# A graph-attention loop rearranged: own edges and x1 ahead of it, scaled identities as the moving operand, division at the output

**Trace summary.** How to read it: one execution, slowest core, us unless ns; L and a number is a source line. 1 busy time by engine, 2 the same in 40 slices (tenths; PEclk the granted TensorE clock), 3 DMA queues, 4 the chain that set the end, 5 groups by cost and what they waited for, 6 DMA issues and landing times.

```text
span 609.4 us, 6448 instructions
## 1 busy us (share of the span) xinstructions
PE 466.6 (77%) x1956; PEld 287.1 (47%) x1956; DVE 337.4 (55%) x1227; ACT 240.2 (39%) x703; POOL 181.3 (30%) x191
## 2 busy tenths in 40 slices
PE   3999797997997397069889777748528999978961
PEld 1455453544554397069633377634213345444451
DVE  4027244562454956741959933560098978757530
ACT  3025528254262412421400010114138888766830
POOL 4100000000000502163003357746488853542011
PEclk9999899997999699569979968967759899999996
DMA  9992000000000000002000011245635644420000
GB/s 336 392 418 86 0 2 0 0 1 0 0 1 0 1 2 1 1 5 59 0 1 1 17 45 52 73 122 181 209 100 137 174 132 113 113 78 17 10 9 14
DMA packets 22165, 44.20 MB, mean 73 GB/s; under 512 B 5001, under 2 KB 12218, under 8 KB 22000
## 3 DMA queue, kind: packets, MB, share of 16 engines
q0 software_dynamic: 6912, 19.11, 11.3%
q1 hardware_dynamic: 15216, 24.65, 11.0%
HBM read 41.64 MB, written 6.62 MB: 79 GB/s over the span
## 4 chain that ended last, share of the span: by engine, by line
PE 38%; DVE 23%; ACT 16%; POOL 10%; issue 7%; DMA 4%; POOLq 0%; DVEq 0%; ACTq 0%
PE PS L326 15%; ACT A L750 6%; PE PS L1410 5%; POOL XG L1319 4%; DVE I L1024 3%; DVE V L1023 3%; POOL A L1361 2%; PE PS L336 2%; ACT JUNK L598 2%; PE PS L353 2%; ACT JUNK L529 2%; PE PS L1533 2%; PE PS L344 2%; DVE UH L1158 2%; PE PS L1594 2%
## 5 line engine op out<-in xcount | busy, mean ns | idle before, releaser
L326 PE MATMUL PS<-AT,UH 128*128 128x512 f32 (+1 forms) x330 | 137.6, 562 | 10.5 <-DVE UH L484 10.5
L326 PEld LDWEIGHTS PS<-AT,UH 128*128 128x128 f32 x330 | 64.8, 200 | 72.2 <-issue 64.0
L1410 PE MATMUL PS<-XG,AT 128*128 128x129 f32 (+1 forms) x484 | 60.2, 286 | 31.8 <-DVE XG L947 22.0
L1361 POOL DMA_INDIRECT A<-tab,IGS x56 | 69.2, 1236 | 48.4 <-ACT A L750 27.7
L1410 PEld LDWEIGHTS PS<-XG,AT 128*128 128x128 f32 x484 | 59.3, 202 | 32.2 <-issue 22.2
L750 ACT ACTIVATE A<-A,EW 128x128 f32<-128x128 f32 x224 | 69.3, 390 | 13.1 <-DVE EW L1099 11.8
L1594 PE MATMUL PS<-A,ident 128*128 128x512 f32 x134 | 68.0, 628 | 7.9 <-ACT A L750 7.4
L374 DVE SCALAR_TENSOR_TENSOR R<-R 128x512 f32<-128x512 f32 (+1 forms) x30 | 18.8, 629 | 88.5 <-ACT R L367 88.5
L1279 POOL TENSOR_TENSOR st<-st,mhalf 128x11 f32<-128x11 f32 (+2 forms) x5 | 7.7, 1541 | 182.4 <-DVE st L817 181.3
L1133 DVE SCALAR_TENSOR_TENSOR UH<-UH,WR 128x128 f32<-128x128 f32 x224 | 49.4, 289 | 0.0
L1594 PEld LDWEIGHTS PS<-A,ident 128*128 128x128 f32 x134 | 23.9, 195 | 46.2 <-ACT A L750 29.2
(11 more groups left out here) (246 smaller groups left out, 764.8 us busy)
## 6 DMA issues: line engine op xcount, KB each, us to landing
A<-in_adj SPq DMA_DIRECT2D x11, 704.0 KB, 16.1
AT<-in_adjT SPq DMA_DIRECT2D x4, 1024.0 KB, 11.1
AT<-in_adjT SPq DMA_DIRECT2D x4, 768.0 KB, 13.5
tab<-AT SPq DMA_DIRECT2D x11, 258.0 KB, 4.1
WR<-in_late SPq DMA_DIRECT2D x1, 1600.0 KB, 23.2
tab<-UH SPq DMA_DIRECT2D x4, 256.0 KB, 2.7
A<-tab,IGS POOLq DMA_INDIRECT x56, 4.0
X<-in_x SPq DMA_DIRECT2D x1, 704.0 KB, 4.1
```

What stands on the lines that cost most here:

```text
L326: last = nc.tensor.matmul(bank(3 * kind + c, hi - lo), src[:, j, :], AT[:, j, lo:hi], start=(j == 0), stop=(j == NT - 1))
L1361: pool.indirect_dma_start(GB[u % NG][:, k, :], None, TAB3[:, :], bass.IndirectOffsetOnAxis(ap=IGS[:, T, k0 + k - 1:k0 + k], axis=0), bound ...
L1410: last = nc.tensor.matmul(bank(t % 6, n), AT[:, j, t * P:(t + 1) * P], src[:, j, 0:n], start=(j == 0), stop=(j == NT - 1))
```

**Timings so far.**

- time, median of 3 runs: 611.72 us (609.91 to 612.02)
- profiled execution, its own time: 611.33 us
- its span: 609.4 us
- busy, share of the span: TensorE 77%, VectorE 55%, ScalarE 39%, GpSimd 30%
- VectorE, ScalarE, TensorE busy between 480 and 490 us: 8.76, 8.56 and 9.00 us of 10, granted clock 1.00
- the same between 580 and 590 us: 3.58, 3.15 and 7.03 us of 10, granted clock 1.00

**Reference program.**

```python
def head(x, S, w1, w2, a, Wlin):
    x1 = x @ w1
    x2 = x @ w2
    E = leaky_relu(x1[:, None, :] + x2[None, :, :], 0.01)
    s = jnp.tanh((E @ a) / 8.0) * 8.0
    s = jnp.exp(s) * S
    s = s / jnp.sum(s, axis=-1, keepdims=True)
    return leaky_relu(s @ x @ Wlin.T, 0.01)
h = relu(layernorm(x))
out = x + concat([head(h, adj, w1[i], w2[i], a[i], Wlin[i]) for i in range(4)]) @ w
```

**Modification.**

- The x2 products start after two of the three chunks of h have been transposed, and the buffer for x2 rows holds all 11 tiles.
- All own rows, x1 and the own edges' scores, tanh and exp are made for the 11 tiles ahead of the loop. The sum x1 + x2 of the own edge adds one product to the bank that x1 was copied from, where two products were made anew.
- The loop has only the 56 gathered slots, cut into 18 units in place of 20. The own edge comes into the numerator as an extra blend when its tile ends.
- A blend no longer scales neighbours' features: it scales the identity by the weight (one diagonal matrix for each head), and TensorE multiplies the gathered rows (stationary) by it. The sum comes out transposed, so the four transposes of a tile go. Gather buffers come free when TensorE has used them, not when ScalarE has.
- The numerator is not divided. Each head's part of the output goes to its own columns of a bank, and VectorE adds the four to x, each times its reciprocal denominator.
- ScalarE does the tanh and exp of unit u before the blends of unit u-1.

```diff
-SLOTS = [c + 1 for c in CAP]
-PARTS = {16: (4, 4, 4, 4), 8: (4, 4), 7: (4, 3), 6: (3, 3), 5: (3, 2), 4: (4,), 3: (3,)}
-UNIT = [(T, sum(PARTS[SLOTS[T]][:i]), n) for T in range(NT) for i, n in enumerate(PARTS[SLOTS[T]])]
+PARTS = {15: (4, 4, 4, 3), 7: (4, 3), 6: (3, 3), 5: (3, 2), 4: (4,), 3: (3,), 2: (2,)}
+UNIT = [(T, sum(PARTS[CAP[T]][:i]), n) for T in range(NT) for i, n in enumerate(PARTS[CAP[T]])]
...
-DEN_AT, DIVIDE, TRANSPOSE, LINEAR, FINAL = 2, 3, 4, 5, 6
-DRAINED = UNITS - 1 + FINAL + 1
+DEN_AT, AGG, LINEAR, LEAKY, FINAL, OUT, SCATTER = 2, 2, 3, 5, 5, 6, 10
+DRAINED = UNITS - 1 + OUT + 1
...
+            act_own_rows(0)
+            for t in range(NT):
+                if t + 1 < NT:
+                    act_own_rows(t + 1)
+                act_x1(t)
+            act.wait_ge(self_score, 1)
+            alink(nc.scalar.activation(SELFS[:, :, :], SELFS[:, :, :], ACT.Tanh, scale=0.125))
+            nc.scalar.activation(SELFS[:, :, :], SELFS[:, :, :], ACT.Exp, scale=8.0).then_inc(self_exp, 1)
+
+            def act_aggregated(t, src):
+                if t >= 2:
+                    act.wait_ge(lin_done, t - 1)
+                nc.scalar.activation(AGT[t % 2], bank(src), ACT.Copy).then_inc(numT_evac, 1)
...
                 def end_steps(u):
-                    if ended(u, TRANSPOSE) is not None:
-                        act_transposed(ended(u, TRANSPOSE))
+                    T = ended(u, AGG)
+                    if T is not None:
+                        act.wait_ge(eg_used, blends_before(FINISH[T] + 1))
+                        act_aggregated(T, 4 + T % 2)
                     if ended(u, LINEAR) is not None:
                         act_linear(ended(u, LINEAR))
 
-                def setup_steps(u):
-                    if begins(u, 2) is not None:
-                        act_x1(begins(u, 2))
-                    if begins(u, 3) is not None:
-                        act_own_rows(begins(u, 3))
+                def diagonal(at, weights):
+
+                    if at >= NE:
+                        act.wait_ge(eg_used, at - NE + 1)
+                    for h in range(HEADS):
+                        ins = nc.scalar.activation(EG[:, at % NE, h * D:(h + 1) * D], ident[:, :], ACT.Copy,
+                                                   scale=weights[:, h:h + 1])
+                    ins.then_inc(eg_ready, 1)
 
                 def blend(u, between):
 
                     T, k0, n = UNIT[u]
                     act.wait_ge(ew_ready, u + 1)
+                    if u == 0:
+                        act.wait_ge(esw_ready, 1)
                     for k in range(n):
-                        at = slots_before(u) + k
-                        src = HX[:, T, 0:D] if k0 + k == 0 else GB[u % NG][:, k, QW:TW]
-                        if at >= NE:
-                            act.wait_ge(eg_used, at - NE + 1)
-                        for h in range(HEADS):
-                            ins = nc.scalar.activation(EG[:, at % NE, h * D:(h + 1) * D], src,
-                                                       ACT.Copy, scale=EW[:, at, h:h + 1])
-                        ins.then_inc(eg_ready, 1)
+                        diagonal(blends_before(u) + k, EW[:, slots_before(u) + k, :])
                         if k == 1:
-                            setup_steps(between)
                             end_steps(between)
-
-                act_own_rows(0)
-                act_x1(0)
+                    if u == FINISH[T]:
+                        diagonal(blends_before(u) + n, EWS[:, T, :])
+
                 for u in range(DRAINED):
-                    if 1 <= u <= UNITS:
-                        blend(u - 1, u)
-                    else:
-                        setup_steps(u)
-                        end_steps(u)
                     if u < UNITS:
                         s2 = sc[:, u % 2, 2, 0:UNIT[u][2] * HEADS]
                         act.wait_ge(score_ready, u + 1)
                         alink(nc.scalar.activation(s2, s2, ACT.Tanh, scale=0.125))
                         nc.scalar.activation(s2, s2, ACT.Exp, scale=8.0).then_inc(exp_ready, 1)
+                    if 1 <= u <= UNITS:
+                        blend(u - 1, u)
+                    else:
+                        end_steps(u)
...
             def dve_out(t):
                 dve.wait_ge(fin_done, t + 1)
-                nc.vector.tensor_tensor(HX[:, t, D:2 * D], HX[:, t, D:2 * D], bank(1, D),
-                                        ALU.add).then_inc(out_ready, 1)
+                for h in range(HEADS):
+                    ins = nc.vector.scalar_tensor_tensor(HX[:, t, D:2 * D], PS[:, t % 2, h * D:(h + 1) * D],
+                                                         DEN[:, t, h:h + 1], HX[:, t, D:2 * D], ALU.mult, ALU.add)
+                    if h < HEADS - 1:
+                        ins.then_inc(out_step, 1)
+                        dve.wait_ge(out_step, t * (HEADS - 1) + h + 1)
+                ins.then_inc(out_ready, 1)
+
+            link(nc.vector.tensor_scalar(aB[:, :], aB[:, :], 1.0 - SLOPE, None, ALU.mult))
+            for t in range(NT):
+                dve.wait_ge(sums_ready, t + 1)
+                for h in range(HEADS):
+                    x12 = PS[:, t % 3, h * D:(h + 1) * D]
+                    ins = nc.vector.scalar_tensor_tensor(x12, x12, 0.0, aB[:, h * D:(h + 1) * D], ALU.max, ALU.mult,
+                                                         accum_out=SELFS[:, t, h:h + 1])
+                ins.then_inc(sums_used, 1)
+            dve.wait_ge(sums_used, NT)
+            dve.wait_ge(x1_evac, NT)
+            link(nc.vector.tensor_tensor(SELFP[:, :, :], PQ[:, :, 0:HEADS], PQ[:, :, HEADS:2 * HEADS], ALU.add))
+            nc.vector.scalar_tensor_tensor(SELFS[:, :, :], SELFP[:, :, :], SLOPE, SELFS[:, :, :], ALU.mult,
+                                           ALU.add).then_inc(self_score, 1)
...
-                        if m:
-                            dve.wait_ge(x1_evac, T + 1)
                         dve.wait_ge(g_here[u % NG], gathered(u))
-                        link.mark(nc.vector.tensor_tensor(s1[:, m:n, :], G[:, m:n, HD:QW],
-                                                          PQ[:, T:T + 1, 0:HEADS].to_broadcast([P, n - m, HEADS]), ALU.add))
-                        if m:
-                            link.mark(nc.vector.tensor_tensor(s1[:, 0, :], PQ[:, T, 0:HEADS], PQ[:, T, HEADS:2 * HEADS],
-                                                              ALU.add))
+                        link.mark(nc.vector.tensor_tensor(s1, G[:, 0:n, HD:QW],
+                                                          PQ[:, T:T + 1, 0:HEADS].to_broadcast([P, n, HEADS]), ALU.add))
                         if u >= 1:
                             link.after(rest)
-                        rest = link.mark(nc.vector.tensor_tensor(TT[:, m:n, :], G[:, m:n, 0:HD],
-                                                                 X1H[:, T:T + 1, :].to_broadcast([P, n - m, HD]), ALU.add))
-                    if ended(u, DIVIDE) is not None:
-                        divide(ended(u, DIVIDE), low)
-                    if u < UNITS and m:
-                        dve.wait_ge(sums_ready, T + 1)
-                        relu_a(u, 0, 1, PS[:, 0:1, :]).then_inc(sums_used, 1)
+                        rest = link.mark(nc.vector.tensor_tensor(TT[:, 0:n, :], G[:, 0:n, 0:HD],
+                                                                 X1H[:, T:T + 1, :].to_broadcast([P, n, HD]), ALU.add))
+                    if u == 0:
+                        dve.wait_ge(self_exp, 1)
+                        nc.vector.tensor_tensor(EWS[:, :, :], SELFS[:, :, :],
+                                                WS[:, :, 0:1].to_broadcast([P, NT, HEADS]), ALU.mult).then_inc(esw_ready, 1)
+                        dve.wait_ge(esw_ready, 1)
+                    if ended(u, LEAKY) is not None:
+                        dve_leaky_sum(ended(u, LEAKY))
+                    if ended(u, OUT) is not None:
+                        dve_out(ended(u, OUT))
+                    if ended(u, DEN_AT) is not None:
+                        total = den_sum(ended(u, DEN_AT))
+                    if u < UNITS:
+                        link.after(rest)
+                        rest = link.mark(relu_a(u, n))
+                    if ended(u, DEN_AT) is not None:
+                        total = den_total(ended(u, DEN_AT), total)
                     if 1 <= u <= UNITS:
                         weigh(u - 1)
+                    if ended(u, DEN_AT) is not None:
+                        den_inverse(ended(u, DEN_AT), total)
                     if u < UNITS:
-                        link.after(rest)
-                        rest = link.mark(relu_a(u, m, n, TT[:, m:n, :]))
-                    if ended(u, DEN_AT) is not None:
-                        summed = den_sum(ended(u, DEN_AT))
-                    if ended(u, LINEAR) is not None:
-                        dve_leaky_sum(ended(u, LINEAR))
```

(209 more changed lines are left out.)

52 lines of the change are left out of this document (21 added, 31 removed).

**Outcome.** New time over old: 0.9704, so faster.

The kernel after took 593.15 us (median of 4 runs, 592.21 to 593.52) against 611.26 for the kernel before, a ratio of 0.9704 (95% interval 0.9682 to 0.9726): 18.1 us less. The profiled execution has a span of 591.1 us.

What follows compares the result with a forecast made beforehand. VectorE was taken to set the loop, with ScalarE overlapped: starting near 452 us, ending near 560, 16 earlier, plus 3 off the drain. That gave 19 to 22 us less: 590 us, between 578 and 602.

Steps and rivals of the forecast that it cites:

- x2 by chunk ends near 425, the first gathers start near 431, the own stage delays VectorE's first unit to 452: Ahead of the loop: x2 ends about 4 us earlier; own stage adds 25 us for 11 tiles, VectorE starts 10 later.
- the feared lower clock: Rival: own stage at lower clock, some 45 us, and loop still alternating; kernel about 615 us; slower given 0.05.
- with the exponentials ahead, VectorE and ScalarE overlap: In the loop: the engines no longer take turns; ScalarE's about 101 us should overlap VectorE's 106 to 108.
- VectorE has 106 to 108 us of work and sets the loop, which ends near 560 us: In the loop: x1 additions 33 us, head sums 47, the rest 25 to 28; VectorE starts near 452.
- the loop ends 16 us earlier, and the drain gives 3: Loop end and drain: 16 us from the loop; drain loses transposes and divisions, gains three dependent output steps per tile.

**Why the time was forecast well and its cause was not.**

**The outcome and its main cause.** The forecast was 590 us, and the kernel takes 593.15 (before 611.26). The main cause of the gain is none of the items that the change is named for. When a tile is complete, ScalarE copies its `Wlin` product and VectorE makes the leaky sum of that copy. Before, both stood in the same unit. VectorE reached the leaky sum ahead of ScalarE's copy and waited in every tile, 27.4 us in 11 waits, 16.5 of them before the last blend. Since each engine runs in program order, the scores behind it came later too, and ScalarE waited 21.4 us for the weights of its blends. The change also moves the copy two units ahead of the leaky sum. With that distance alone put into the old kernel, by making the leaky sum two units later, it took 596.13 us, 15.5 less than 611.62: the waits for the copy fell to 0.6 us, and ScalarE's for the weights to 10.2. That run also moved the last product and the output sum, which follow the leaky sum, and gave the copies a third buffer.

The opposite test is weaker. With the copy only one unit ahead of the leaky sum in the new kernel, and each tile's `Wlin` product behind the previous tile's last product on TensorE, 25.6 us of these waits came back and it took 602.53 us, 9.4 more. That run changed two things at once, and the two shares do not add up: the rest of the change is worth about 3 us when the leaky sum has its distance (596.13 to 593.15), and about 9 while it waits (611.26 to 602.53).

**Step "x2 by chunk ends near 425, the first gathers start near 431, the own stage delays VectorE's first unit to 452": right.** The own stage is the work for own rows, x1 and own edges that now stands ahead of the loop. Measured: 424.7, 430.7 and 451.5 us. With x2 begun only after all chunks the kernel took 4.6 us more, as that step has it. The own stage took 2.05 us a tile where 2.3 was estimated, with TensorE busy for 22.31 of 22.60 us at a granted clock of 1.00, so the feared lower clock did not come.

**Step "with the exponentials ahead, VectorE and ScalarE overlap": wrong.** With the old order of exponentials, blends and weights put back into the new kernel it took 587.7 us, about 5 less. Once the waits of the leaky sum are gone, the order changes nothing from the first blend to the last (105.7 us against 105.2), and the new one starts the blends 4 us later, because the first weights stand behind a second unit's head sums. The prediction saw both engines less than nine tenths busy and supposed why. The profile of before had the reason in one row: the leaky sum, with 27.4 us of idle time before it, ended by ScalarE's copy.

**Step "VectorE has 106 to 108 us of work and sets the loop, which ends near 560 us": the time came, but by luck.** VectorE's last score ends at 560.13 us. The work was estimated well: adding x1 took 32.6 us and the head sums 49.6, where 33 and 47 were summed, and all the rest about 28, where 25 to 28 was estimated. But 12.2 us of that rest, the leaky and output sums of the last tiles above all, come only behind the last score. From its first unit to that score VectorE is busy for 98.0 of 108.7 us, and the gap is filled by idle time that the sum did not have, 8.7 us of it waits for the last products that the output sums read one unit later. Nor does VectorE alone set the loop: ScalarE still has 9.8 us of blends to do behind the last score. From first to last blend ScalarE is busy for 93.79 of 105.80 us, and 11.2 of its 12.0 idle us are waits for VectorE's scores.

**Step "the loop ends 16 us earlier, and the drain gives 3": mis-sized in opposite ways.** The 16 us compare VectorE's end with a pair of blends that starts at 575.80 us, and one more blend follows that pair. At one and the same point, the end of the last blend, the gain is 10.5 us (580.38 to 569.88); the drain from there to the last scatter shrank by 7.8 (18.53 to 10.76), not 3. The reason given for the 3, that transposes and divisions go, fits: with the old blends, transposes and divisions in the new kernel the drain is 13.5 us, 2.7 longer. What was left out is that the `Wlin` product of a tile no longer waits behind the last product of the tile before: with that put back, and the copy one unit ahead of the leaky sum, the drain is 15.4 us, 4.6 longer, and its tiles come 3.46 us apart in place of 2.02 (3.73 before). So the total, 18 us where 19 to 22 was summed, is right by terms that made up for each other.

**Where the rest of the change went.** From VectorE's first unit to the end of the last blend the old kernel takes 138.4 us, the old one with the late leaky sum 127.6, the new one 118.4. So everything else together shortens the loop by 9.2 us more. But VectorE's first unit comes 37.7 us after the start of the last piece of h, where it came 29.1 us after it in the old kernel with the late leaky sum. That is 8.6 later: the work of own edges and x1 was moved rather than saved, and even this takes the earlier x2, without which the first unit comes after 44.5 us. What is left of the rest is in the drain, 14.6 us in the old kernel with the late leaky sum and 10.8 in the new one. Scaled identities and output denominators bought no time: with the old blends, divisions and transposes the new kernel took 590.56 us. Own edges outside the loop were not tried alone, so how the 9.2 us divide between them and the rest of the rearrangement stays open. So does whether more distance for the output sum would take the 15.4 us that VectorE now waits for last products; no run moved it in the new kernel.

The Trainium skill, page "Perfetto Trace Analysis", section "Optimization Strategy", tells the reader to take the gaps on the engine in question and to find for each the semaphore and the instruction that ended it. The trace agrees: the row with 27.4 us ended by ScalarE's copy led to the 15.5 us. The Trainium skill, same page, section "Identifying the Most-Contended Engine", says that the busy share of matmuls does not tell well how close TensorE is to its limit. The runs agree so far: TensorE is busy for 112.18 of 130.30 us in the old loop, more than VectorE or ScalarE, and the run that gave the leaky sum its distance in that loop has the same products and is 15.5 us faster.

**What to carry to other kernels.**

When engines run in program order, look at every wait of an engine inside the loop by what ended it, also where the waiting instruction is a small one off the main path: a 0.7 us instruction that waits 2.5 us holds up everything behind it, and giving it two more steps of distance can be worth more than a rearrangement of the work. In a diff, read the changed lags as carefully as the changed operations. Compare two versions at the same event of the same engine, and count as gain only what is not paid again ahead of the loop.

**What the runs showed of the hardware.**

In the kernel after, TensorE has no product to do from 448.87 to 465.45 us, between the own edges' products and the first blends. When it starts again, its granted clock is 0.57 from 465 to 471 us, near the lower of its two levels (1.2 GHz), with TensorE busy for 5.55 of these 6 us; from 471 to 481 us it is 1.00 (2.4 GHz). The kernel with the old order of exponentials, which starts its blends 4 us sooner, begins them at a low clock as well (0.51 from 460 to 466 us), and so does the kernel before (0.50 from 450 to 456 us). No run begins its blends at the full clock, so what the low clock costs here is not shown.
